# A graph layer whose gathers pace it: the small tiles of layer two moved in among the large ones

## The chip, the core and the metric

The kernel runs on one core of one Trainium2 chip. The metric is the device time of one execution in microseconds (us), lower is better. A core has five engines with an instruction queue each, which run side by side and meet only at semaphores: PE (TensorE, matmuls), DVE (VectorE), ACT (ScalarE), POOL (GpSimd, which here also issues the indirect gathers) and SP (which issues plain DMAs).

## The reference

A spline convolution network on a graph of 3125 nodes and 100000 edges. Each edge has three coordinates; on each a degree-1 spline with 5 knots gives two non-zero weights, so an edge has 8 weights among 125 kernel matrices. Three such layers follow one another; the second, which is what changes, takes 64 features per node to 64:

```python
def spline_conv(x, row, col, basis, idx, W, b):
    z = jnp.einsum('ni,kio->nko', x, W).reshape(N * K, Fout)     # K = 125
    gathered = z[col[:, None] * K + idx]
    msg = jnp.einsum('es,eso->eo', basis, gathered)
    out = jax.ops.segment_sum(msg, row, num_segments=N)
    deg = jax.ops.segment_sum(jnp.ones_like(msg[:, 0]), row, num_segments=N)
    return out / jnp.maximum(deg, 1.0)[:, None] + b

h = elu(spline_conv(ones, row, col, basis, idx, stn1_w, stn1_b))
h = elu(spline_conv(h, row, col, basis, idx, stn2_w, stn2_b))    # layer two
h = elu(h @ stn3_w + stn3_b);  t = h @ stn4_w + stn4_b
new_pseudo = clip(pseudo + t[col] - t[row], 0, 1)                # layer three uses these
return layernorm(x + spline_conv(x, row, col, basis2, idx2, conv_w, conv_b))
```

## The kernel before

The program first sorts the edges into slots by their row node (`place_edges`), runs layer one, then layer two (`conv`), a small dense stage, layer three (`last_conv`) and the final normalization. Only `conv` and two lines of its caller change.

Nodes stand in 25 blocks of 128. A block has 32 tiles of 128 edge slots ("near" tiles: 32 slots for each node). Edges that do not fit go to overflow rounds of 8 small tiles each (the code calls them `over_round`, `o`, `r`); here 13 rounds are used.

In `conv`, PAIRS = 12 pairs of blocks are worked in a loop, block 24 alone after it, and a round of small tiles follows each pair and the lone block. One block is a half of a pair:

- POOL gathers the 96 features of every edge from `table` in DRAM, one indirect DMA per tile (lines 1322, 1332): 32 for a half into one of the two buffers of `feat`, 8 for a round into the one buffer of `feat_o`. Before a half it waits until the half before the last is used up; before a round, until the round before it is used up (line 1328). Each tile list is first copied as indices (lines 1319, 1329).
- DVE makes the spline weights: the hats of a half (`hats`, lines 558 to 568), their products (line 1101), and per unit of 4 tiles the 125 weights (`basis`, line 1109). For a small tile it makes `basis_o` and `apart_o` (lines 1133, 1137).
- ACT copies the 32 input features to `x_part` (line 1182, once per 8 tiles, after the gathers of that part have landed), spreads the 64 hidden features of a unit into block-diagonal form (`apart`, line 1188, four copies) and copies the result of PE from PSUM into `agg` (line 1196; line 1214 for a small tile).
- PE multiplies a unit (line 1248), after both halves weighs the pair with 128 matmuls (`weigh`, line 1257) and turns the sums (line 1264). Then come the 8 small tiles (line 1286), a weighing of their own, a turn, and the matmuls that add the round to the rows of all blocks (line 1295), whose PSUM tile `add_ps` is `agg_ps` itself, the tile of the units.
- SP stores `x_part` and `x_part_o` to DRAM for layer three.

Every engine runs its instructions in the order written; the loop bodies are `half`, `half`, `rows`, `over_round`. After the lone block and its round, `each_round` steps over the rounds that are not used, and the block of code ends for all engines together.

Of the kernel before, what the change touches and what calls it, by code (L numbers as in the profile page):

```python
# [4 lines left out]
F32 = mybir.dt.float32  # L5
# [7 lines left out]
P = 128  # L13
# [63 lines left out]
def spline_net(nc, x, src, dst, attr, w1, b1, w2, b2, w3, b3, w4, b4, wc, bc, out):  # L77
    with ExitStack() as ctx:
# [48 lines left out]
        with ExitStack() as c2:  # L127
            extra = sb("extra2", [P, NT, FH], F32, c2)
            conv(nc, sb, ps, sem, held, rec, hat_consts, of_block, of_half, iota, ident, rounds, blocks, extra, hid, ov_lo, ov_hi, w2, table, x_slots)
            finish(nc, sb, sem, (*node_sems, 2), blocks, extra, inv_degree, bt2, FH, hid, "two")  # L130
# [906 lines left out]
def conv(nc, sb, ps, sem, held, rec, hat_consts, of_block, of_half, iota, ident, rounds, blocks, extra, hid, ov_lo, ov_hi, weights, table, x_slots):  # L1037
# [6 lines left out]
    R = 2  # L1044
    NH = NM // 2
    with ExitStack() as c:
        up, down = sb("up" + name, [P, TPB, D, KS], F32, c), sb("down" + name, [P, TPB, D, KS], F32, c)
        wt = sb("wt" + name, [K, F * F], F32, c)
        hat01 = sb("hat01" + name, [P, TPB, KS * KS], F32, c)
        up_o, down_o = sb("up_o" + name, [P, OT, D, KS], F32, c), sb("down_o" + name, [P, OT, D, KS], F32, c)  # L1050
        hat01_o, basis_o = sb("hat01_o" + name, [P, OT, KS * KS], F32, c), sb("basis_o" + name, [P, R, K], F32, c)
        basis = sb("basis" + name, [P, R, UT, K], F32, c)
        apart = sb("apart" + name, [P, R, UT, NQ, F], F32, c)
        apart_o = sb("apart_o" + name, [P, R, NH, F], F32, c)
# [3 lines left out]
        rows_t = sb("rows_t" + name, [2 * F, P], F32, c)  # L1058
# [4 lines left out]
        rows_ps = ps("rows_ps" + name, [P, 512], F32, c)  # L1063
        turned_ps = ps("turned_ps" + name, [P, 512], F32, c)
        add_ps = agg_ps[:, :, :].rearrange("p u n -> p (u n)")
        banks = [(b, min(b + 512 // F, NT)) for b in range(0, NT, 512 // F)]
        basis_ready, apart_ready, apart_clear, unit_done, unit_copied, rows_ready, rows_copied, turned, weights_in, s_dve = [sem(n + name) for n in (
            "basis_ready_", "apart_ready_", "apart_clear_", "unit_done_", "unit_copied_", "rows_ready_", "rows_copied_", "turned_", "weights_in_", "dve_h_")]
        o_unit_ready, o_tile_done, o_copied, o_rows_ready, o_rows_copied, o_turned, o_dve, o_spread, o_add_done, o_added = [
            sem("o_" + n + name) for n in ("unit_ready_", "tile_done_", "copied_", "rows_ready_", "rows_copied_", "turned_", "dve_",  # L1070
                                           "spread_", "add_done_", "added_")]
        PARTS = 4
        came = [[sem(f"came{u}_{h}_{name}") for h in range(PARTS)] for u in range(2)]
        O_PARTS = 2
        o_came = [sem(f"o_came{h}_{name}") for h in range(O_PARTS)]
# [3 lines left out]
        o_x_ready, o_x_free, o_x_stored, o_index_ready = [sem("o_" + n) for n in ("x_ready", "x_free", "x_stored", "index_ready")]  # L1079
        block = c.enter_context(nc.Block())  # L1080

        @block.vector
        def _(dve):
            ch, och = Chain(nc.vector, s_dve), Chain(nc.vector, o_dve)
            nc.vector.memset(apart[:, :, :, :, :], 0.0).then_inc(apart_clear, 1)
            dve.sem_inc(basis_ready, 1)
            dve.sem_inc(o_unit_ready, 1)
            used = used_rounds(dve, rounds)
            nc.vector.memset(extra[:, :, :], 0.0)
            ch.did(nc.vector.memset(up[:, :, :, :], 0.0))  # L1090

            def half(it, u):

                c = it * 2 + u
                e = bass.ds(c * TPB, TPB)
                ch.need((s_dve, ch.now()))
                dve.wait_ge(basis_ready, c * NU + 1)
                t = hats(ch, rec[:, e, A0:A0 + D], [P, TPB, D, KS], hat_consts, up, down, up, rec[:, e, ROW])
                hat = up
                ch.need(t)  # L1100
                t = ch.did(nc.vector.tensor_tensor(hat01[:, :, :].rearrange("p t (a b) -> p t a b", a=KS),
                                                   hat[:, :, 0, :].unsqueeze(3).to_broadcast([P, TPB, KS, KS]),
                                                   hat[:, :, 1, :].unsqueeze(2).to_broadcast([P, TPB, KS, KS]),
                                                   ALU.mult))
                ch.need(t)
                for i in range(NU):
                    ts = slice(i * UT, (i + 1) * UT)
                    dve.wait_ge(unit_done, c * NU + i + 1)
                    nc.vector.tensor_tensor(basis[:, i % R].rearrange("p t (a b) -> p t a b", b=KS),  # L1109
                                                   hat01[:, ts, :].unsqueeze(3).to_broadcast([P, UT, KS * KS, KS]),  # L1110
                                                   hat[:, ts, 2, :].unsqueeze(2).to_broadcast([P, UT, KS * KS, KS]),
                                                   ALU.mult).then_inc(basis_ready, 1)

            ostart, oper = och.n, HATS + 3

            def over_round(o):

                och.turn(ostart, o, oper)
                e = bass.ds(o * OT + BASE, OT)
# [9 lines left out]
                for j in range(OT):  # L1129
                    if j % (OT // O_PARTS) == 0:  # L1130
                        dve.wait_ge(o_came[j // (OT // O_PARTS)], (o + 1) * (16 * OT // O_PARTS))
# [1020 lines left out]
```

## Time and profile before

| | us |
|---|---|
| median of 3 runs | 3454.33 |
| lowest and highest of them | 3449.43, 3456.05 |
| the profiled execution, its own time | 3458.66 |
| its span, first to last instruction | 3456.8 |
| PE busy | 2161.1 (63%) |
| POOL busy | 2139.7 (62%) |
| DVE busy | 1647.1 (48%) |
| ACT busy | 1415.9 (41%) |

The span is 1.9 us shorter than the execution's own time. Busy shares over the whole span say little here, because the stages follow one another and each has its own limit; layer two lies between 1475 and 2793 us of the span, and has to be read by itself. DMA-issuing instructions of SP are not counted as busy; the indirect DMAs of POOL are shown with the time in which POOL makes them.

### The profile page before, as it was taken

What the parts mean: (1) busy time and instruction counts of PE and PEld (TensorE: products, weight loads), DVE (VectorE), ACT (ScalarE), POOL (GpSimd) and SP (SyncE); (2) the same over time, 40 slices, a digit from 0 to 9 for tenths busy, and PEclk for the clock granted to TensorE, in tenths of its full rate; (3) what the DMA queues carried; (4) which work ended last, traced back from release to release, by engine and by line L of the source; (5) the groups of instructions that cost most, each with busy time, mean ns of one, the idle gap of its engine ahead of it and who ended that gap; (6) DMA issues with size and microseconds to landing.
All of it is one profiled execution on the core that took longest, in us unless ns stands there. A gap on an engine that the chain in (4) does not pass through costs nothing. (4 is left out here: it accounts for less than half of the span.)

```text
span 3456.8 us, 65583 instructions
## 1 busy us (share of the span) xinstructions
PE 2161.1 (63%) x21627; PEld 1805.8 (52%) x21627; DVE 1647.1 (48%) x4309; ACT 1415.9 (41%) x2487; POOL 2139.7 (62%) x2135
## 2 busy tenths in 40 slices
PE   3364544535443199737776667776766747888886
PEld 2364534535343198425554545555555535777775
DVE  9864444434443285522323333323233337777775
ACT  6242322223221011034465565445555415666664
POOL 0177777777777532067777777777777115777772
PEclk9965666665655556768899989999998957999998
DMA  2000000000000100022222222212222102222221
GB/s 89 1 3 3 3 3 3 3 3 3 3 3 3 29 17 0 0 72 46 50 51 49 51 50 44 51 45 51 49 47 49 15 15 24 28 28 28 28 28 19
DMA packets 217879, 93.94 MB, mean 27 GB/s; under 512 B 195283, under 2 KB 198638, under 8 KB 217578
## 3 DMA queue, kind: packets, MB, share of 16 engines
q0 software_dynamic: 63904, 47.85, 8.3%
q1 hardware_dynamic: 153666, 42.88, 5.6%
q10 hardware_dynamic: 260, 2.56, 0.2%
q8 instruction: 30, 0.49, 0.1%
q14 instruction: 19, 0.16, 0.0%
HBM read 68.52 MB, written 25.00 MB: 27 GB/s over the span
## 5 line engine op out<-in xcount | busy, mean ns | idle before, releaser
L540 POOL DMA_INDIRECT slots<-record,slot_i x784 | 761.5, 971 | 404.3 <-issue 246.6
L1322 POOL DMA_INDIRECT feattwo<-table,index x800 | 794.1, 993 | 256.0 <-issue 236.1
L1248 PE MATMUL agg_pstwo<-aparttwo,basistwo 128*125 128x256 f32 x1600 | 447.3, 433 | 331.2 <-ACT aparttwo L1188 228.1
L1248 PEld LDWEIGHTS agg_pstwo<-aparttwo,basistwo 128*125 128x125 f32 x1600 | 329.5, 215 | 445.6 <-issue 391.6
L410 PE MATMUL row_bc<-ident,col_row 128*128 128x128 f32 x791 | 162.5, 369 | 444.0 <-ACT col_lo_b L382 442.8
L1548 POOL DMA_INDIRECT t_far<-t_nodes,t_index x296 | 361.6, 1222 | 90.2 <-issue 90.2
L410 PEld LDWEIGHTS row_bc<-ident,col_row 128*128 128x128 f32 x791 | 135.8, 201 | 448.9 <-issue 448.2
L1109 DVE TENSOR_TENSOR basistwo<-hat01two,uptwo 128x500 f32<-128x500 f32 x200 | 134.7, 683 | 405.2 <-PE agg_pstwo L1248 404.3
L1188 ACT COPY aparttwo<-feattwo 32x256 f32<-32x256 f32 x800 | 320.9, 401 | 9.6
L381 ACT COPY col_row<-row 128x7 f32 (+1 forms) x113 | 22.3, 197 | 698.5 <-DVE junk L473 651.7
L1196 ACT COPY aggtwo<-agg_pstwo 125x1024 f32<-125x1024 f32 x200 | 202.4, 1012 | 249.1 <-PE agg_pstwo L1248 245.6
L1257 PEld LDWEIGHTS rows_pstwo<-aggtwo,wttwo 125*64 125x64 f32 x6656 | 274.0, 137 | 46.6 <-issue 46.6
L1257 PE MATMUL rows_pstwo<-aggtwo,wttwo 125*64 125x64 f32 (+1 forms) x6656 | 278.3, 246 | 31.2 <-ACT aggtwo L1214 15.6
L423 PE MATMUL lookup<-places,hot_t 128*128 128x50 f32 x1568 | 266.4, 338 | 35.9 <-ACT hot_t L398 35.9
L423 PEld LDWEIGHTS lookup<-places,hot_t 128*128 128x128 f32 x1568 | 257.0, 255 | 43.4 <-issue 41.4
L1916 PE MATMUL agg_ps<-apart,basis 128*125 128x128 f32 x1600 | 221.2, 297 | 61.6 <-DVE basis L1665 61.4
L1916 PEld LDWEIGHTS agg_ps<-apart,basis 128*125 128x125 f32 x1600 | 204.7, 207 | 65.8 <-issue 64.7
L473 DVE SCALAR_TENSOR_TENSOR junk<-row_bc,col_row,lower 128x128 bf16<-128x128 f32 x784 | 220.9, 346 | 0.0
L796 PE MATMUL sum_ps<-hat 128*25 128x20 f32 (+1 forms) x1824 | 97.2, 220 | 131.1 <-POOL hat L764 124.1
L524 DVE TENSOR_TENSOR slot_i<-part,near 128x28 int32<-128x28 f32 x28 | 5.3, 188 | 335.8 <-SPq L549 335.7
L796 PEld LDWEIGHTS sum_ps<-hat 128*25 128x25 f32 x1824 | 94.9, 136 | 134.2 <-issue 134.0
L1792 ACT COPY agg<-agg_ps 125x1024 f32<-125x1024 f32 x100 | 101.1, 1011 | 139.5 <-PE agg_ps L1916 139.0
(318 smaller groups left out, 3804.9 us busy)
## 6 DMA issues: line engine op xcount, KB each, us to landing
feattwo<-table,index POOLq DMA_INDIRECT x800, 2.5
x_slots<-x_part SPq DMA_DIRECT2D x25, 512.0 KB, 2.9
apart<-x_slots SPq DMA_DIRECT2D x400, 32.0 KB
slots<-record,slot_i POOLq DMA_INDIRECT x784, 2.1
slots<-zeros SPq DMA_DIRECT2D x1, 5544.0 KB, 20.8
t_far<-t_nodes,t_index POOLq DMA_INDIRECT x296
apart_o<-x_slots SPq DMA_DIRECT2D x208, 8.0 KB
rec<-slots SPq DMA_DIRECT2D x12, 224.0 KB, 2.5
```

The source lines that it names most:

```text
L410: nc.tensor.transpose(row_bc[:, u, j, 0:EP], col_row[:, u, j:j + 1].to_broadcast([EP, P]), ident[:EP, :EP])
L423: last = nc.tensor.matmul(lookup[:EP, u, j * 2 * NT:(j + 1) * 2 * NT], hot_t[:, u, j, 0:EP], places[:, u, j].rearrange("p w h -> p (w h)") ...
L473: last = nc.vector.scalar_tensor_tensor(out=junk[:, j, 0:EP], in0=row_bc[:EP, v, j, 0:EP], scalar=col_row[:, v, j:j + 1], in1=lower[:EP, 0 ...
L540: pool.indirect_dma_start(slots, bass.IndirectOffsetOnAxis(ap=slot_i[:, u, j:j + 1], axis=0), record[:, u, j, :], None).then_inc(sent[u], 16)
L796: last = nc.tensor.matmul(sum_ps[0:KS * KS, v, h, jj * n:(jj + 1) * n], hat01[:, v, j, :], hat2[:, v, j * n:(j + 1) * n], start=True, stop ...
L1188: last = nc.scalar.copy(apart[k, i % R, :, q, :], feat[k, u, i * UT:(i + 1) * UT, 0:F])
L1196: nc.scalar.copy(agg[:, :, u, :].rearrange("p f (q t) -> p f q t", q=NQ)[:, :, :, i * UT:(i + 1) * UT], agg_ps[:K, i % 2, :].rearrange("p ...
L1248: last = nc.tensor.matmul(agg_ps[:K, i % 2, j * NQ * F:(j + 1) * NQ * F], basis[:, i % R, j, :], apart[:, i % R, j].rearrange("p q f -> p ...
L1257: last = nc.tensor.matmul(rows_ps[u * F:(u + 1) * F, 0:P // 2 if lone else P], wt[:, f * F:(f + 1) * F], of, start=(f == 0), stop=(f == F ...
L1322: pool.indirect_dma_start(feat[:, u, j, :], None, table, bass.IndirectOffsetOnAxis(ap=index[:, u, j:j + 1], axis=0)).then_inc(came[u][j * ...
L1548: pool.indirect_dma_start(t_far[:, j, :], None, t_nodes, bass.IndirectOffsetOnAxis(ap=t_index[:, j:j + 1], axis=0)).then_inc(t_came, 16)
L1916: last = nc.tensor.matmul(agg_ps[:K, at % 2, j * NQ * F:(j + 1) * NQ * F], basis[:, i % R, j, :], apart[:, i % R, j].rearrange("p q f -> p ...
```

## The change

`conv` is written anew with the same sums in another order.

- The lone block 24 and the last round are worked first, before the loop (`first(LONE)`); the loop over the pairs ends the layer.
- The 8 small tiles of a round stand between the units of a pair's first half, in the order of the table `FIRST`. The gathers of the small tiles stand between the four parts of the half's gathers.
- Each block is weighed by itself (128 matmuls of 64 columns), and so is the round: three weighings a pair in place of two (one of them was 128 columns wide). The weighing of the round comes before units 6 and 7 of the first half.
- The adding matmuls have PSUM of their own (`add_ps`, two banks in turn) and run between units 1 and 2 of the second half; the sum is taken over in four steps.
- The turned round is copied to SBUF (`turned_ot`), and the instruction that spreads it over the blocks reads it from there and not from PSUM.
- The hats are made by `ramps`: four small instructions on the 3 coordinates and one wide difference, for the 32 near and 8 small tiles together, in place of five wide instructions.

```diff
-            with pe.Fori(0, PAIRS) as it:
-                for u in range(2):
-                    half(it, u)
-                rows(it, False)
-                over_round(it)
-            half(PAIRS, 0)
-            rows(PAIRS, True)
-            over_round(PAIRS)
+    FIRST = [("u", 0), ("u", 1), ("r", 0), ("r", 1), ("u", 2), ("u", 3), ("r", 2), ("r", 3), ("u", 4), ("u", 5),
+             ("r", 4), ("r", 5), ("r", 6), ("r", 7), ("u", 6), ("u", 7)]
...
+        add_ps = ps("add_ps" + name, [P, 2, 512], F32, c)
...
+def ramps(ch, parts, knee, up):
+    v, ts = ch.eng, slice(parts[0][0].start, parts[-1][0].stop)
+    for to, at, _ in parts:
+        ch.did(v.tensor_scalar(knee[:, to, :, 1], at, 1.0, None, ALU.min))
+        ch.did(v.tensor_scalar(knee[:, to, :, 2], at, 1.0, 2.0, ALU.max, ALU.min))
+        ch.did(v.tensor_scalar(knee[:, to, :, 3], at, 2.0, 3.0, ALU.max, ALU.min))
+        t = ch.did(v.tensor_scalar(knee[:, to, :, 4], at, 3.0, None, ALU.max))
+    ch.need(t)
+    t = ch.did(v.scalar_tensor_tensor(out=up[:, ts], in0=knee[:, ts, :, 0:KS], scalar=1.0, in1=knee[:, ts, :, 1:KS + 1],
+                                      op0=ALU.add, op1=ALU.subtract))
+    ch.need(t)
+    for to, _, taken in parts:
+        t = ch.did(v.scalar_tensor_tensor(out=up[:, to, 0, :], ...))
+    return t
+
+def hat_pairs(ch, ts, up, hat01):
+    n = ts.stop - ts.start
+    return ch.did(ch.eng.tensor_tensor(hat01[:, ts, :].rearrange("p t (a b) -> p t a b", a=KS), ...))
...
+            def spread_out(ch, r):       # DVE
...
+                dve.wait_ge(o_turned_copied, r.round + 1)
+                nc.vector.tensor_tensor(spread[:, :, :], turned_ot[:, :].unsqueeze(1).to_broadcast([P, NT, F]),
                                         hi_o[:, :].unsqueeze(2).to_broadcast([P, NT, F]), ALU.mult).then_inc(o_spread, 1)
+                for n, (b0, b1) in enumerate(banks):
+                    dve.wait_ge(o_add_done, r.round * NB + n + 1)
+                    nc.vector.tensor_tensor(extra[:, b0:b1, :], extra[:, b0:b1, :], ...).then_inc(o_added, 1)
...
+            def rows_o(r):               # ACT
+                hold(act, o_rows_ready, r.round + 1, held["act"])
+                nc.scalar.copy(rows_ot[:, :], rows_o_ps).then_inc(o_rows_copied, 1)
...
+            def first(h):                # ACT
+                set_apart(h, 0)
+                for kind, i in FIRST:
+                    if kind == "u":
+                        if i + 1 < NU:
+                            set_apart(h, i + 1)
+                        take(h, i)
+                    else:
+                        take_mini(h, i)
+                        if i == OT - 1:
+                            rows_o(h)
+                x_mini(h)
+                turned_o(h)
+                rows(h)
...
+            first(LONE)                  # PE
+            add(LONE)
+            with pe.Fori(0, PAIRS) as it:
+                a, b = Half(it, 0), Half(it, 1)
+                first(a)
+                unit(b, 0)
+                unit(b, 1)
+                add(a)
+                for i in range(2, NU):
+                    unit(b, i)
+                rows(b)
...
+            def take_minis(r):           # POOL
+                hold(pool, o_x_ready, r.round + 1, held["pool"])
+                if r is not LONE:
+                    hold(pool, o_unit_ready, r.round * OT, held["pool"])
...
+            first(LONE)
+            with pool.Fori(0, PAIRS) as it:
+                first(Half(it, 0))
+                b = Half(it, 1)
+                take(b)
+                for p in range(PARTS):
+                    part(b, p)
```

POOL, the body of the loop over the pairs, before (`feattwo` is `feat`, `feat_otwo` is `feat_o`; a DMA row with x32 is 32 gathers of one tile each):

```order
L1319 COPY index<-rec 128x32
L1322 DMA feattwo<-table,index 128x96 x32
L73 ISA
L73 REGISTER_ALU
L1319 ISA
L1319 COPY index<-rec 128x32
L1322 DMA feattwo<-table,index 128x96 x32
L73 ISA
L73 REGISTER_ALU
L1329 ISA
L1329 COPY index_o<-rec 128x8
L1332 DMA feat_otwo<-table,index_o 128x96 x8
```

and the first half of the same loop's body now, from its first gathers on:

```order
L1486 DMA feattwo<-table,index 128x96 x8
L73 REGISTER_ALU
L73 ISA
L1494 ISA
L1494 COPY index_o<-rec 128x8
L1500 DMA feat_otwo<-table,index_o 128x96 x2
L1486 DMA feattwo<-table,index 128x96 x8
L1500 DMA feat_otwo<-table,index_o 128x96 x2
L1486 DMA feattwo<-table,index 128x96 x8
L1500 DMA feat_otwo<-table,index_o 128x96 x4
L1486 DMA feattwo<-table,index 128x96 x8
```

The 8 gathers of a round stood behind the 64 of a pair; they now stand behind each part of the first half, and their count is the same.

PE, in the loop over the pairs, the end of the second half, the weighing of the pair and the start of the small tiles, before (`aggtwo`, `wttwo` are the copied sums and the weights):

```order
L1248 MATMUL agg_pstwo<-aparttwo,basistwo 125x256 x4
L73 ISA
L1257 MATMUL rows_pstwo<-aggtwo,wttwo 64x128 x128
L73 REGISTER_ALU
L1264 MATMUL turned_pstwo<-ident,rows_ttwo 128x128
L73 ISA
L73 REGISTER_ALU
L1286 MATMUL agg_pstwo<-apart_otwo,basis_otwo 125x512 x2
```

and now, the end of a pair's first half, from the last small tile on:

```order
L1386 MATMUL agg_pstwo<-apart_otwo,basis_otwo 125x512 x2
L73 REGISTER_ALU
L1394 MATMUL rows_pstwo<-aggtwo,wttwo 64x64 x128
L73 REGISTER_ALU x3
L1376 MATMUL agg_pstwo<-aparttwo,basistwo 125x256 x4
L73 REGISTER_ALU x2
L1376 MATMUL agg_pstwo<-aparttwo,basistwo 125x256 x4
L73 REGISTER_ALU x2
L1402 MATMUL turned_pstwo<-ident,rows_ottwo 64x64 x2
L73 REGISTER_ALU
L1394 MATMUL rows_pstwo<-aggtwo,wttwo 64x64 x128
L1402 MATMUL turned_pstwo<-ident,rows_ttwo 64x64 x2
```

The small tiles' weighing has moved in front of the last two units of the first half, and that half is weighed without waiting for the second.

PE, what stands behind the loop over the pairs, before:

```order
L1248 MATMUL agg_pstwo<-aparttwo,basistwo 125x256 x32
L1257 MATMUL rows_pstwo<-aggtwo,wttwo 64x64 x128
L1267 MATMUL turned_pstwo<-ident,rows_ttwo 64x64 x2
L1286 MATMUL agg_pstwo<-apart_otwo,basis_otwo 125x512 x16
L1257 MATMUL rows_pstwo<-aggtwo,wttwo 64x64 x128
L1267 MATMUL turned_pstwo<-ident,rows_ttwo 64x64 x2
L1295 MATMUL agg_pstwo<-hid,hot_otwo 128x512 x3
L1295 MATMUL agg_pstwo<-hid,hot_otwo 128x64
```

and the last rows of the loop now, behind which nothing of layer two is left but the unused rounds:

```order
L1376 MATMUL agg_pstwo<-aparttwo,basistwo 125x256 x4
L73 REGISTER_ALU
L1394 MATMUL rows_pstwo<-aggtwo,wttwo 64x64 x128
L73 REGISTER_ALU
L1402 MATMUL turned_pstwo<-ident,rows_ttwo 64x64 x2
L1449 REGISTER_ALU
L1449 COMPARE_AND_BRANCH
```

The lone block and its round have moved from behind the loop to before it.

## Rows read from the trace of the kernel before

**Rows 1.** Groups of instructions, layer two, POOL: count, busy and mean ns, idle before.

```profile
L1322 POOL DMA_INDIRECT feattwo<-table,index x800 | 794.1, 993 | 256.0 <-issue 236.1 <-POOL index L1319 19.9
...
L1332 POOL DMA_INDIRECT feat_otwo<-table,index_o x104 | 103.3, 993 | 39.3 <-issue 29.0 <-POOL index_o L1329 10.3
...
L1319 POOL CAST index<-rec 128x32 int32 x24 | 7.6, 316 | 88.4 <-ACTq L1166 80.5 <-ACT aparttwo L1188 7.8
```

**Rows 2.** Waits of POOL, layer two: who for whom, us in total, times, longest.

```profile
POOL index L1319 <- ACTq L1166: 80.5, 1, 80.5
POOL index_o L1329 <- ACT x_part_o L1221: 21.8, 1, 21.8
...
POOL index L1319 <- ACT aparttwo L1188: 12.7, 4, 4.9
```

**Rows 3.** Timeline (start, us, engine, line, idle before): layer two's start and end.

```profile
1475.35 1.76 DVE L1085 MEMSET aparttwo<- 128x2048 f32 x1 [6.49 <-PEq L1000]
...
1477.45 0.23 POOL L1319 CAST index<-rec 128x32 int32 x1 [80.51 <-ACTq L1166]
...
2714.44 1.02 POOL L1332 DMA_INDIRECT feat_otwo<-table,index_o  x1 [0.31 <-issue]
...
2775.75 1.82 DVE L1144 TENSOR_TENSOR extra<-extra,agg_pstwo 128x1600 f32<-128x1600 f32 x1 [3.17 <-PE agg_pstwo L1295]
2792.90 1.82 DVE L952 TENSOR_TENSOR node_two<-blocks,extra 128x1600 f32<-128x1600 f32 x1 [15.33 <-PEq L1046]
```

**Rows 4.** Timeline: a unit, both widths of weighing, two small tiles.

```profile
1505.10 1.64 ACT L1188 COPY aparttwo<-feattwo 32x256 f32<-32x256 f32 x4
...
1506.77 1.01 ACT L1196 COPY aggtwo<-agg_pstwo 125x1024 f32<-125x1024 f32 x1
...
1507.04 1.96 PE L1248 MATMUL agg_pstwo<-aparttwo,basistwo 128*125 128x256 f32 x8 [0.74 <-ACT aparttwo L1188]
...
1575.45 14.19 PE L1257 MATMUL rows_pstwo<-aggtwo,wttwo 125*64 125x128 f32 x256 [1.19 <-ACT aggtwo L1196]
...
1591.86 1.93 ACT L1214 COPY aggtwo<-agg_pstwo 125x1024 f32<-125x1024 f32 x2 [0.92 <-PE agg_pstwo L1286]
...
2743.40 7.69 PE L1257 MATMUL rows_pstwo<-aggtwo,wttwo 125*64 125x64 f32 x256 [1.19 <-ACT aggtwo L1196]
```

**Rows 5.** Timeline: the first block, a part's last gather and the units behind it.

```profile
1508.86 0.94 POOL L1322 DMA_INDIRECT feattwo<-table,index  x1 [0.30 <-issue]
...
1511.29 0.40 ACT L1182 COPY x_part<-feattwo 128x256 f32<-128x256 f32 x1 [3.51 <-DMA feattwo<-table,index]
...
1513.53 6.40 PE L1248 MATMUL agg_pstwo<-aparttwo,basistwo 128*125 128x256 f32 x16 [4.53 <-ACT aparttwo L1188]
...
1517.32 1.01 ACT L1196 COPY aggtwo<-agg_pstwo 125x1024 f32<-125x1024 f32 x1 [1.38 <-PE agg_pstwo L1248]
```

**Rows 6.** Windows: PE, PEld, DVE, ACT, POOL busy; then PEclk, DMA share, GB/s.

```profile
1484.00:1524.00 40.00, 16.45 (x49) 12.41 (x49) 8.59 (x14) 17.93 (x38) 30.37 (x32) 0.67 0.28 73
...
1700.00:1800.00 100.00, 70.92 (x693) 52.42 (x689) 32.22 (x58) 53.87 (x102) 75.99 (x78) 0.91 0.21 49
```

**Rows 7.** Timeline: gathers beside DVE instructions, layers two (16..) and three (30..).

```profile
1609.93 1.82 DVE L1141 TENSOR_TENSOR hid<-turned_pstwo,hi_otwo 128x1600 f32<-128x1600 f32 x1 [11.53 <-PE turned_pstwo L1267]
...
1611.20 0.94 POOL L1322 DMA_INDIRECT feattwo<-table,index  x1 [0.30 <-issue]
...
1620.41 0.66 DVE L558 TENSOR_TENSOR uptwo<-rec,up_c 128x480 f32<-128x480 f32 x1 [0.87 <-DVE extra L1144]
1620.68 1.21 POOL L1322 DMA_INDIRECT feattwo<-table,index  x1 [0.30 <-issue]
...
3055.04 0.27 DVE L1625 TENSOR_SCALAR moved<-moved 128x216 f32<-128x216 f32 x1
...
3060.25 2.03 DVE L1640 TENSOR_TENSOR hat<-up 128x1800 f32<-128x1800 f32 x1
...
3061.23 1.88 POOL L1548 DMA_INDIRECT t_far<-t_nodes,t_index  x1 [0.30 <-issue]
```

More of the change, by code:

```diff
@@ new lines, in prepare @@
+            def prepare(h):
+                ch.need((s_dve, ch.now()))
+                if h is not LONE:
+                    dve.wait_ge(basis_ready, h.turn * NU)
+                    if not h.second:
+                        dve.wait_ge(o_unit_ready, h.round * OT)
+                parts = [from_rec(near, bass.ds(h.block * TPB, TPB))]
+                if not h.second:
+                    parts.append(from_rec(far, bass.ds(h.o * OT + BASE, OT)))
+                ch.need(ramps(ch, parts, knee, up))
+                ch.need(hat_pairs(ch, slice(0, TPB if h.second else TPB + OT), up, hat01))
@@ L1252, in weigh, with unit @@
-            def weigh(lone):
+            def unit(h, i):
+                at = (i if h.second else POS["u", i]) % 2
+                hold(pe, basis_ready, h.turn * NU + i + 1, held["pe"])
+                hold(pe, apart_ready, h.turn * NU + (NU + i + 1), held["pe"])
+                hold(pe, agg_copied, h.user(i) + 1, held["pe"])
+                for j in range(UT):
+                    last = nc.tensor.matmul(agg_ps[:K, at, j * NQ * F:(j + 1) * NQ * F], basis[:, i % 2, j, :],
+                                            apart[:, i % 2, j].rearrange("p q f -> p (q f)"), start=True, stop=True)
+                last.then_inc(agg_done, 1)
@@ L1259, in weigh, with turn @@
                 return last
[L1261 to L1264 removed]
+            def turn(to, rows):
                 for u in range(2):
                     k = slice(u * F, (u + 1) * F)
[L1267 to L1269 removed]
@@ new lines, in add, with first @@
+            def add(r):
+                hold(pe, o_spread, r.round + 1, held["pe"])
+                for n, (b0, b1) in enumerate(banks):
+                    hold(pe, o_added, r.round * NB + n + 1, held["pe"])
+                    nc.tensor.matmul(add_ps[:, n % 2, 0:(b1 - b0) * F], hot_o[:, :],
+                                     spread[:, b0:b1, :].rearrange("p t f -> p (t f)"), start=True, stop=True).then_inc(o_add_done, 1)
+            def first(h):
+                for kind, i in FIRST:
+                    if kind == "u":
+                        unit(h, i)
+                    else:
+                        mini(h, i)
+                        if i == OT - 1:
+                            weigh_o(h)
+                turn_o(h, h.turn + 1)
+                rows(h)
@@ L1298, in over_round @@
[L1298 to L1307 removed]
+                    mini(r, j)
+                weigh_o(r)
+                turn_o(r, NT + 1)
+                add(r)
+                hold(pe, o_turned_copied, r.round + 1, held["pe"])
@@ L1335, in _, with take @@
-            with pool.Fori(0, PAIRS) as it:
-                for u in range(2):
-                    half(it, u)
-                over_round(it)
-            half(PAIRS, 0)
-            over_round(PAIRS)
+            def take(h):
+                if h is not LONE:
+                    hold(pool, apart_ready, h.turn * NU, held["pool"])
+                    hold(pool, x_ready, h.turn, held["pool"])
+                nc.gpsimd.tensor_copy(index[:, h.feat, :], rec[:, bass.ds(h.block * TPB, TPB), COL]).then_inc(index_ready, 1)
+                hold(pool, index_ready, h.turn + 1, held["pool"])
```

442 lines of the change are left out of this document (238 added, 204 removed).

## The prediction

> **What bounds layer two now.** I read four views in this order. The groups of instructions of POOL give what a gather costs: 904 of them (800 and 104), 0.993 us each on average, and about 0.30 us between two that is charged to nobody ("issue", 236.1 us over the 800) [rows 1]. So POOL can issue one every 1.288 us and no faster. The waits of POOL say how much of the layer it stood still: after its first instruction only 21.8 us for `x_part_o` and 12.7 us for used-up halves, 34.5 us together; the 80.5 us are the time before the layer [rows 2]. The timeline at both ends closes the account [rows 3]: POOL starts at 1477.45 and its last gather ends at 2714.44 + 1.02 = 2715.46, a stretch of 1238.0 us; less the 34.5 that is 1203.5 us of work that only POOL can do. DVE's last sum ends at 2775.75 + 1.82 = 2777.57, so 62.1 us of the layer come after the last gather. Then 15.3 us pass until `node_two`, with PE's instruction queue as the last to arrive. The reader is to see that POOL is the bound for 97% of its stretch, and that PE, DVE and ACT matter at two places: where they keep POOL waiting, and behind the last gather.
>
> The changed kernel issues the same 904 gathers and the same 38 index copies. The gain can only come out of the 34.5, the 62.1 and the start.
>
> **The start.** POOL's first copy waits until ACT has seen DVE's first memset end (1475.35 + 1.76 = 1477.11) [rows 3]. The new code lets POOL start without it. I take -1.5 us; the ends are 0 and -2.1 (1477.45 - 1475.35).
>
> **Does the rest keep POOL's pace?** A pair costs POOL 72 x 1.288 + 3 index copies at (0.32 + 0.8) = 96 us [rows 1]. The longest other queue is ACT. Per pair: 16 units at 1.64 + 1.01 [rows 4] = 42.4; 8 copies to `x_part` at 0.40 [rows 5] = 3.2; 8 small tiles at 1.93 / 2 [rows 4] = 7.7; three weighings, behind each of which ACT stands, at 7.69 + 1.19 [rows 4] = 26.6; the small copies and the hand-overs between engines I put at 8, an estimate from the 0.5 to 1.2 us that such a hand-over shows. Sum 88 us. That is under 96, so I take POOL as the bound throughout; the margin of 8 us is what the first rival is about. Weighing three times costs PE 3 x 7.69 = 23.1 a pair where the two of before cost 14.19 + 7.69 = 21.9 [rows 4]: 1.2 us more, hidden under the gathers. The other moved parts (`ramps`, `prepare`, the adding matmuls, SP's stores, which are the same 38) lie beside gathers too and cost nothing while the 8 us last.
>
> **POOL's waits.** With two buffers of `feat`, half t needs half t-2 used up, which has one whole half of gathers (32 x 1.288 = 41 us or more) to happen; ACT's last use of a first half comes about 20 us after its last part has landed. So the 12.7 go. `feat_o` has one buffer: the round of a pair must be used up when POOL is one part into the next pair. A whole second half lies between, except once: the lone block is followed directly by the first pair. There POOL arrives 1.1 + 8 x 1.288 = 11.4 us after the lone block's last gather, while ACT still has to see the part land (1.5: 1508.86 + 0.94 to 1511.29 [rows 5]), copy and spread it (0.4 + 1.64), take a unit (1.01), take four small tiles (4 x 1.2 with hand-overs), wait for the round's weighing (8.9), spread once more (1.64) and take two units (about 4): 24 us. So one wait of 13 us, in which nothing is queued on POOL but gathers, and everybody waits for those. Ends: 0 and 25 (the weighing at half speed, +8, and a slow unit or two). 13 - 34.5 = -21.5 us.
>
> **The tail.** The last thing gathered is now part 3 of the last second half. With no lag: landing 1.5, copies and spreads up to the last unit 0.4 + 1.64 + 1.01 + 1.64, the unit 0.27 + 1.96, its copy 1.01, weighing 1.19 + 7.69, a turn and two small copies 1.5: 20 us. But ACT comes late to that half: behind the landing of the first half's last part it has 1.64 + 0.4 + 1.01 + 4.8 + 8.9 + 1.64 + 4 and then the first half's own weighing and copies, 10.4, together 33; the 8 units of the second half take 8 x 2.9 = 23 and its weighing 10.4; the gathers between the two landings take 32 x 1.288 + 1.1 = 42.3. So 1.5 + 33 + 23 + 10.4 - 42.3 = 26 us, and 1 for the adding matmuls in between: 27. Ends: 20, and 45 (both weighings at half speed, 2 x 7.7, and slow units). 27 - 62.1 = -35.1 us. PE is again the last to step over the unused rounds, so the 15.3 us stay; the trace has no other such place, and I leave 5 us either way for it.
>
> **The gathers themselves.** Their count is fixed, their length is not. A gather that starts while DVE runs an instruction with two inputs in SBUF is longer: 1.21 in place of 0.94 beside the hats (L558), 1.88 beside L1640 in layer three; beside L1141, which reads one input from PSUM, it is 0.94 [rows 7]. (993 - 944) ns x 904 = 44 us of layer two is this, with 944 the undisturbed 0.94. Of it the new code takes away a part and adds another. Away: 25 chains of five wide hats become one wide instruction each; a chain meets one or two gathers at 0.3 to 0.46 each, I take 0.5 x 25 and half of it back: -7. Added: 13 times the spread of the round now reads both inputs from SBUF for 1.82 us, longer than the distance of two gathers, so it always meets one; between the 0.27 of the first row and the 0.94 of L1640, which is as long, I take 1.1 because every start inside it is held to its end: +14. Added too: 152 narrow instructions of `ramps` (12 a pair, 8 for the lone block), nearest row 0.27 us for 216 elements; they come back to back, I take +3. Sum +10, ends -15 and +30.
>
> The Trainium skill, "SBUF — State Buffer", section "Who interferes with whom", says that an instruction with two SBUF inputs contends with GpSimd's reads, but infers that making DMA descriptors is not held by it. By that inference the spread would cost nothing and the sum below would be 14 us lower. The trace does not agree: the gathers of 1.21 and 1.88 us are such a case [rows 7].
>
> **Sum.** -1.5 - 21.5 - 35.1 + 10 = -48 us. The profiled execution took 3458.66 us, 4.3 more than the median; 3458.66 - 48 = 3410.6, and against the median 3454.33 - 48 = **3406 us**. All low ends together: -2 - 34.5 - 42 - 15 - 5 = -99; all high ends: 0 - 9.5 - 17 + 30 + 5 = +8.
>
> **Rivals.**
>
> 1. *PE's clock makes the layer slower.* For the whole layer PE would now get its units as parts land, 10 us apart, with pauses. Before, only the first block is like that, and there the granted clock is 0.67, against 0.91 later [rows 6]: after a pause of 4.5 us the first unit took 3.79 us (1513.53 to 1517.32) and not 1.96, which is 1.2 in place of 2.4 GHz [rows 4, 5]. If everything ran so, a pair would take 16 x 3.8 + 8 x 2 + 3 x 15.4 + 6 for adding = 129 us: (129 - 96) x 12 = 396 us more, 3800 us. If only the three weighings ran so, ACT's 88 become 111, and 12 x 15 = 180 more: 3586. It decides from 100 us a pair on (48 / 12 above 96). Against it: behind the slow units of that first block the weighing took 14.19 us, 55 ns for each of 256 steps of 128 columns, which is 2.4 GHz, and a PE that falls behind has no pauses left and speeds up. 6%. The Trainium skill, "TensorE: Matmul & The Clock Gate", section "HAM oscillation — how this bites in real kernels", warns of just this pattern, pieces of work between waits that each start at the low clock; the trace agrees for the units. By that rule alone the 3.8 us hold for the first unit of every part, which the gathers hide, and the sum stays.
> 2. *The gathers pay it back.* If each spread held a gather for 1.7 us and each narrow instruction for its whole 0.27: 22 + 41 - 7 = +56 in place of +10, a change of -2, 3452 us. For it: POOL is the bound, so every such us counts. Against: a gather needs DVE's side only for a part of its time, as 0.27 lost beside the 0.66 of L558 shows. 6%.
> 3. *Hand-overs fill the 8 us.* At 98 us a pair, 12 x 2 = 24 are lost: 3430 us. For it: ACT's queue holds the next spread behind the round's weighing. 14%.
> 4. *No wait at all and shorter gathers*: -1.5 - 34.5 - 35 - 5 = -76, 3378 us. 12%.
>
> **Chances and range.** Forecast (3386 to 3424) 62%, then as given. Differences under 0.2% (7 us) cannot be told from none here, as the three runs differ by that. Faster: 62 + 14 + 12 = 88, less 1 for the edge of rival 3: 0.87; same 0.06; slower 0.07. The range leaves out rival 1, half of rival 2 and the outer edge of rival 4: 3372 to 3442.
>
> **What would show it.** In the new profile: POOL's first copy about 1476; one wait of some 13 us on `index_o` (L1494) in the first pair and none later; 96 us from one pair to the next; mean gather 0.99 to 1.02 us with the long ones beside the spread; last gather near 2702 and the last copy to `blocks` 27 us behind. The prediction is wrong if POOL's waits on `apart` or `x_part` return in every pair (rival 1 or 3), or if the mean gather is over 1.04 us (rival 2).

## The result, and the profile after

| | before | after |
|---|---|---|
| median, us (4 runs each, side by side) | 3455.01 | 3409.87 |
| lowest and highest | 3449.43, 3456.05 | 3409.05, 3411.6 |
| profiled execution, its own time | 3458.66 | 3409.05 |
| layer two's last gather ends | 2715.46 | 2710.90 |
| from there to the last store into `blocks` or `extra` | 62.1 | 27.9 |
| from there to `node_two` | 15.33 | 6.78 |

The ratio is 0.9873, 95% interval 0.9856 to 0.989: 1.3% faster, 45 us. The forecast was 3406.

First the groups and waits of POOL after, the answer to [rows 1, 2] (groups: busy, mean ns, idle before; waits: us in total, times, longest):

```profile
L1486 POOL DMA_INDIRECT feattwo<-table,index x800 | 807.6, 1010 | 257.6 <-issue 237.5 <-POOL index L1480 20.1
...
L1500 POOL DMA_INDIRECT feat_otwo<-table,index_o x104 | 105.9, 1019 | 38.0 <-issue 27.4 <-POOL index_o L1494 10.3 <-ACT aparttwo L1286 0.3
```

```profile
POOL index L1480 <- POOLq L1000: 78.5, 1, 78.5
...
POOL index_o L1494 <- ACT x_part_o L1316: 15.0, 1, 15.0
```

One wait of 15.0 us is left where three rows stood. The gathers have become longer: 807.6 + 105.9 = 913.5 us against 897.4, so 16.1 us more for the same 904.

The timeline of after (start, us, engine, line, idle before) at the layer's start, at that wait in the first pair, and at the end, the answer to [rows 3]:

```profile
1474.65 1.76 DVE L1156 MEMSET aparttwo<- 128x2048 f32 x1 [6.49 <-PEq L1000]
1474.77 0.23 POOL L1480 CAST index<-rec 128x32 int32<-128x32 f32 x1 [78.49 <-POOLq L1000]
...
1554.46 1.61 POOL L1494 CAST index_o<-rec 128x8 int32 x1 [14.97 <-ACT x_part_o L1316]
...
2709.96 0.94 POOL L1486 DMA_INDIRECT feattwo<-table,index  x1 [0.31 <-issue]
...
2721.53 0.40 ACT L1277 COPY x_part<-feattwo 128x256 f32<-128x256 f32 x1
...
2737.53 0.21 ACT L1321 COPY rows_ttwo<-rows_pstwo 128x64 f32<-128x64 f32 x1 [7.95 <-PE rows_pstwo L1394]
2738.58 0.21 ACT L1323 COPY blocks<-turned_pstwo 128x64 f32 x1 [0.84 <-PE turned_pstwo L1402]
2745.57 1.82 DVE L952 TENSOR_TENSOR node_two<-blocks,extra 128x1600 f32<-128x1600 f32 x1 [22.03 <-PEq L1084]
```

POOL no longer waits for DVE's memset. In the tail ACT copies the last part at 2721.53, 10.6 us after its last gather ended, and without idle time ahead of it: it is ACT that is late, not the transfer. The whole account up to `node_two`, which starts 47.3 us earlier:

| step | predicted | measured | from |
|---|---|---|---|
| the layer begins earlier in the span | | -0.7 | 1474.65 against 1475.35 |
| POOL's start | -1.5 | -2.0 | 1474.77 against 1477.45, less 0.7 |
| POOL's waits | -21.5 | -19.5 | 15.0 against 34.5 |
| POOL's work | +10 | +17.6 | 1236.1 - 15.0 against 1203.5 |
| tail behind the last gather | -35.1 | -34.2 | 27.9 against 62.1 |
| gap up to `node_two` | 0 | -8.5 | 6.78 against 15.33 |

Two steps were off by 8 us each, in opposite directions: POOL's work and the gap. The experiments go after these two, after the wait that is left, and after the pace of the other engines. Each run is given with its ratio to the kernel before, timed beside it; runs of different groups are compared by these ratios.

### The profile page after: what moved, and what is told of

It reads as the page before. It is cut to its first block and busy times, and to the rows that moved or that the text cites. A ratio compares the mean times of both kernels' runs of the same rounds, so it can differ in the third digit from the quotient of the medians.

```text
span 3407.3 us, 72341 instructions
## 1 busy us (share of the span) xinstructions
PE 2161.5 (63%) x24783; PEld 1805.5 (53%) x24783; DVE 1592.7 (47%) x4323; ACT 1420.8 (42%) x2524; POOL 2156.6 (63%) x2135
## 5 line engine op out<-in xcount | busy, mean ns | idle before, releaser
L1486 POOL DMA_INDIRECT feattwo<-table,index x800 | 807.6, 1010 | 257.6 <-issue 237.5
L1394 PEld LDWEIGHTS rows_pstwo<-aggtwo,wttwo 125*64 125x64 f32 x9728 | 287.9, 138 | 60.3 <-issue 60.3
L1394 PE MATMUL rows_pstwo<-aggtwo,wttwo 125*64 125x64 f32 x9728 | 292.0, 222 | 41.9 <-ACT aggtwo L1292 26.4
L381 ACT COPY col_row<-row 128x7 f32 (+1 forms) x113 | 22.3, 197 | 697.8 <-DVE junk L473 650.9
L2106 PE MATMUL agg_ps<-apart,basis 128*125 128x128 f32 x1600 | 220.5, 297 | 62.1 <-DVE basis L1855 61.7
L1386 PE MATMUL agg_pstwo<-apart_otwo,basis_otwo 64*125 64x512 f32 x416 | 125.5, 698 | 78.3 <-ACT aggtwo L1292 75.5
```

What stands on the lines that cost most here:

```text
L1394: last = nc.tensor.matmul(to[u * F:(u + 1) * F, :], wt[:, f * F:(f + 1) * F], agg[:, f, of, u * H:(u + 1) * H], start=(f == 0), stop=(f == ...
L1486: pool.indirect_dma_start(feat[:, h.feat, j, :], None, table, bass.IndirectOffsetOnAxis(ap=index[:, h.feat, j:j + 1], axis=0)).then_inc(ca ...
L2106: last = nc.tensor.matmul(agg_ps[:K, at % 2, j * NQ * F:(j + 1) * NQ * F], basis[:, i % R, j, :], apart[:, i % R, j].rearrange("p q f -> p ...
```

## The experiments

**The spread from PSUM.** Of the 16.1 us, 15.7 lie at the gathers beside the spread, the instruction that writes `hid`: 12 of the 13 spreads hold one (the first holds the index copy of 1.61 us shown above). The edit:

```diff
-                dve.wait_ge(o_turned_copied, r.round + 1)
-                nc.vector.tensor_tensor(spread[:, :, :], turned_ot[:, :].unsqueeze(1).to_broadcast([P, NT, F]),
+                dve.wait_ge(o_turned, r.round + 1)
+                nc.vector.tensor_tensor(spread[:, :, :], turned_o_ps.unsqueeze(1).to_broadcast([P, NT, F]),
```

> The changed kernel with one edit: DVE spreads the round straight from PSUM instead of from the copy in SBUF, and ACT's copy goes. Theory (POOL's stretch sets the layer, and an instruction with two SBUF inputs holds the gather beside it): the 13 gathers beside the spread fall from 2.15 to 0.94 us, the mean gather by 0.016, and the time by 13 x 1.2 = 15 us, to 3395. Rival 1 (the length of the spread or its writing holds the gather, not where its input lies): the 13 gathers stay at about 2 us and the time at 3410. Rival 2 (what POOL saves comes back as waits, the other queues being as late): shorter gathers, but new waits of 15 us or a longer tail, 3410.

Measured: 3395.62 us, ratio 0.9827 (0.9813 to 0.9841), so 14 us less than after by the medians and 16 by the ratios, whose intervals do not meet. The timeline after and with this edit, at the spread of the second pair:

```profile
1719.46 1.83 DVE L1212 TENSOR_TENSOR hid<-turned_ottwo,hi_otwo 128x1600 f32<-128x1600 f32 x1 [0.68 <-ACT turned_ottwo L1309]
1719.82 2.29 POOL L1486 DMA_INDIRECT feattwo<-table,index  x1 [0.30 <-issue]
```

```profile
1717.51 1.82 DVE L1211 TENSOR_TENSOR hid<-turned_pstwo,hi_otwo 128x1600 f32<-128x1600 f32 x1
1718.50 0.94 POOL L1477 DMA_INDIRECT feattwo<-table,index  x1 [0.30 <-issue]
```

The spread is as long as before and writes the same tile; only its input has moved (and ACT's small copy is gone), and the gather beside it is back at 0.94. Rival 1 falls. Rival 2 holds for 3.6 us: the tail grew to 31.5, as with a faster POOL the other engines are further behind at the end.

**Own buffer for the lone block's pieces.**

```diff
-                hold(pool, o_x_ready, r.round + 1, held["pool"])
-                if r is not LONE:
-                    hold(pool, o_unit_ready, r.round * OT, held["pool"])
-                nc.gpsimd.tensor_copy(index_o[:, :], ...)
+                if r is not LONE:
+                    hold(pool, o_x_ready, r.round, held["pool"])
+                nc.gpsimd.tensor_copy(own(index_os, r)[:, :], ...)
```

> The changed kernel with one edit: the lone block's pieces have a buffer, an index and semaphores of their own (all 8 of that round are waited for as one), so POOL does not wait for them in the first pair. Theory: the one wait of 15.0 us goes and nothing takes its place, tail 28 us as before: 3395. Rival: ACT and PE are 15 us behind at that place and stay so; the wait comes back on the halves' buffers or in the tail, 3410.

The buffer lies in the tile `hid`, which the spread writes only later. Measured: 3391.11 us, ratio 0.9814 (0.9801 to 0.9827). POOL has no wait inside the layer any more, the tail is 30.1. The time fell by 18.8 us: the wait of 15.0 and, in this run's trace, gathers of 908.0 us in all, 5.5 less than after, against a tail 2.2 longer.

**The pieces behind the units.** Only the order of one table and of POOL's gathers changes:

```diff
-    FIRST = [("u", 0), ("u", 1), ("r", 0), ("r", 1), ("u", 2), ("u", 3), ("r", 2), ("r", 3), ...]
+    FIRST = [("u", i) for i in range(NU)] + [("r", j) for j in range(OT)]
```

> The changed kernel with one edit: a pair's piece tiles are gathered and taken behind the units of the first half, not among them. Theory: POOL comes to the first pair's pieces 31 us later, when the lone block's are long used up, so the wait of 15.0 us goes; ACT has at most the 33 us behind the first half that the prediction counted, now 24, so the tail is 21 to 28 us: 3388 to 3395. Rival (the order among the units is what keeps ACT in time): the round's weighing now stands right ahead of the first half's own, ACT comes late to every second half, POOL waits or the tail grows by 15 us or more: 3410 or above.

Measured: 3380.92 us, ratio 0.9785 (0.977 to 0.98): more than was expected. The wait is gone, the tail 25.5, and the gathers take 899.9 us in place of 913.5, though the spread reads SBUF as in the changed kernel. The timeline of this run at a spread:

```profile
1704.64 0.95 POOL L1485 DMA_INDIRECT feattwo<-table,index  x1 [0.30 <-issue]
1705.03 1.82 DVE L1211 TENSOR_TENSOR hid<-turned_ottwo,hi_otwo 128x1600 f32<-128x1600 f32 x1 [7.46 <-ACT turned_ottwo L1308]
1705.89 1.77 POOL L1485 DMA_INDIRECT feattwo<-table,index  x1 [0.30 <-issue]
```

A gather under way when the spread begins is not touched; the next one starts inside the spread and ends 0.81 us after it (1707.66 against 1706.85). In the changed kernel it ends 0.82 us after it too (1722.11 against 1721.29), but starts 0.5 us earlier and so loses more. All 25 such gathers of the two runs (12 and 13), which start 0.15 to 1.13 us into the spread, end 0.81 to 0.82 us behind it. A gather is not slowed, it is held to the end of the instruction, and what that costs is set by when it arrives.

The spread is 5.9 of the 13.6 us saved. The rest shows when what every gather takes over 0.944 us is put down to one DVE instruction, the last that ended while the gather ran and at least 0.75 us before its end (us, layer two, worked out from the timelines; the last two columns belong to runs below):

| beside | before | changed | pieces behind | wide hats | both edits |
|---|---|---|---|---|---|
| hats and their products | 13.5 | 13.9 | 14.5 | 13.0 | 14.2 |
| `basis` of the units | 22.3 | 18.6 | 16.4 | 23.4 | 20.9 |
| `apart_o`, `basis_o` of the small tiles | 8.1 | 11.2 | 3.6 | 10.1 | 5.7 |
| the spread | 0 | 15.7 | 9.8 | 16.5 | 0 |
| all others | 0.2 | 0.8 | 2.2 | 0.7 | 0.8 |

With the pieces behind the units, 7.6 us less are lost beside the small tiles. How much of such a shift is chance is not known: two kernels with the same loop, the one before and that without its unused rounds (below), differ by 2.8 us in the sum.

**Half of the gathers left out.** This shows the pace of the other engines by themselves.

```diff
-                for j in range(p * TPB // PARTS, (p + 1) * TPB // PARTS):
+                for j in range(p * TPB // PARTS, p * TPB // PARTS + TPB // PARTS // 2):
```

> The changed kernel with half of the gathers of each part left out (the other half of the rows is zero): POOL needs (32 + 8) x 1.29 + 3.4 = 55 us a pair, so the other queues set the pace. Theory (the prediction's sum): ACT needs 88 us a pair, the time is about 12 x 8 = 96 us less, 3314. Rival (hand-overs fill the margin): 94 to 96 us a pair, 3390 to 3410. Rival (PE at the low clock): over 100 us a pair, above 3450.

Measured: 3361.24 us in one run, in none of the three forecasts. From pair to pair ACT's stores into `blocks` are 94.9 us apart (97.2 in the changed kernel), so the margin under POOL's pace is 2.3 us and not 8. That is the pace of the second forecast; the time is shorter still because the lone block (14 us) and the first pair (11 us) go faster too. POOL's wait, and ACT's from 1600 to 2600 us, some 10.5 pairs:

```profile
POOL index L1482 <- ACT aparttwo L1288: 399.0, 22, 33.5
```

```profile
ACT rows_ttwo L1323 <- PE rows_pstwo L1396: 145.1, 19, 7.9
ACT aggtwo L1294 <- PE agg_pstwo L1378: 135.0, 54, 4.8
ACT rows_ottwo L1306 <- PE rows_pstwo L1396: 79.5, 10, 7.9
ACT rows_ttwo L1323 <- issue: 23.8, 3, 7.9
ACT blocks L1325 <- PE turned_pstwo L1404: 18.4, 22, 0.9
ACT aggtwo L1300 <- PE agg_pstwo L1388: 17.0, 40, 0.5
```

Behind the weighings ACT stands (145.1 + 23.8 + 79.5) / 10.5 = 24 us a pair, about as predicted (26.6); in the other hand-overs (135.0 + 18.4 + 17.0) / 10.5 = 16, where the prediction estimated 8. Most of it is the 135.0, in 54 waits of 2.5 us: units that come late from PE. Some of them stand at the end of PE's loop, as here:

```profile
2114.95 0.33 PE L1404 MATMUL turned_pstwo<-ident,rows_ttwo 64*64 64x64 f32 x4 [0.63 <-ACT rows_ttwo L1323]
2119.39 6.13 PE L1378 MATMUL agg_pstwo<-aparttwo,basistwo 128*125 128x256 f32 x16 [4.11 <-issue]
```

PE waits 4.1 us for nothing but its own queue (in 3 of 11 turns; in the others ACT's spread ends the pause, after 4.6 to 4.8 us), and then the two units take 6.13 us in place of 2 x 1.96; over the first of them the granted clock was 0.50.

**The wide hats again**, in place of the ramps:

```diff
-                ch.need(ramps(ch, parts, knee, up))
+                for to, at, taken in parts:
+                    t = hats(ch, at, [P, to.stop - to.start, D, KS], hat_consts, up[:, to], down[:, to], up[:, to], taken)
+                ch.need(t)
```

> The changed kernel with one part undone: in place of the narrow ramps DVE runs the five wide hats of before for each set of tiles. The prediction counted -7 us for the wide hats that go and +3 for the narrow instructions that come, so undoing it would cost 4 us: 3414. Theory now (in the trace of the changed kernel the gathers beside the ramps are as much longer as those beside the old hats were): no change, 3410 within 3. Rival (the ramps hold more gathers than the hats did, which is why the gathers grew by 16 and not by 10): 3400 to 3404.

Measured: 3413.46 us, ratio 0.9876 (0.9861 to 0.9891) beside 0.9873 of the change. The times cannot tell 4 us from nothing; the rival with 6 to 10 us the other way falls. The gathers took 917.0 us, 3.5 more than in the changed kernel, but not for the hats: beside the hats and their products the wide form lost 13.0 us and the ramps 13.9, and what grew lies beside the units (table above), hardly more than the 2.8 us by which two runs of one loop differ. So the net -4 of the prediction is not borne out; the trace shows no gain from the ramps.

**Both: spread from PSUM and pieces behind.**

> The spread from PSUM and the pieces behind the units together. If POOL alone sets the layer: in the kernel with the pieces behind, 26 gathers beside the spread are 9.8 us too long in all, so 3381 - 10 = 3371. If the other queues, which need 95.7 us a pair with half of the gathers left out, are the nearer bound: POOL waits or the tail grows by what is saved, 3376 to 3381.

Measured: 3374.55 us (3371.04 to 3378.65), ratio 0.9767 (0.9754 to 0.978), the lowest ratio of the kernels here and 35 us under the changed one. It lies between the two expectations. Its interval meets that of the pieces behind alone, so the times do not show that the second edit adds to the first. POOL's waits on ACT come to 1.5 us and the tail to 23.5, so the other queues do not hold it; the gathers take 894.8 us, 5.1 less and not 9.8, as those beside units and small tiles became longer by 6.6.

**The weighing in one piece**, on top of both edits, and on the kernel with half of the gathers:

```diff
-                    for u in range(2):
-                        last = nc.tensor.matmul(to[u * F:(u + 1) * F, :], wt[:, f * F:(f + 1) * F], agg[:, f, of, u * H:(u + 1) * H], ...)
+                    last = nc.tensor.matmul(to, wt[:, f * F:(f + 1) * F], agg[:, f, of, :], ...)
```

> As the run with both edits, and the weighing is issued in one piece of 128 columns per step instead of two of 64 (half as many matmuls, each of them twice as wide). Theory (PE's jump back at the loop's end takes 3.9 us because the body is too long to be held, as the body of the kernel before was not): with 384 matmul records less a pair the jump is back at 0.2 us, the other queues have some 6 us more room a pair, the tail behind the last gather is 3 to 6 us shorter: 3371 - 5 = 3366. Rival (the jump does not hang on the length of the body): it stays at 3.9 us, and the time at that of the run with both edits less 0.6 for the last weighing.

> Half of the gathers left out as before (the other half of the rows is zero), and the weighing issued in one piece of 128 columns per step. There the other queues set the pace: 95.7 us a pair with the weighing in two pieces, of which 3.9 is the jump at the end of PE's loop and about 2 the slow units after that pause. Theory (length of the body): 95.7 - 3.7 - 2 - 3 x 0.6 = 88 us a pair. Rival (jump not changed by the length): 95.7 - 1.8 = 94 us a pair.

Measured: 3615.41 us, ratio 1.0465 (1.0451 to 1.048), and 3596.06 in one run with 112.9 us a pair. Both expectations of the time failed, but the jump did what the theory said. The jumps of PE's loop over the pairs (ns: shortest, median, longest), after and with whole weighings:

```profile
L1449 PEldq COMPARE_BRANCH  x12: 79/3948/4107, 1670.2 to 2738.2; - x12
```

```profile
L1435 PEldq COMPARE_BRANCH  x12: 76/208/208, 1689.9 to 2947.1; - x12
```

The packets of the instruction queue over the whole execution (packets, MB, share), before, after and with whole weighings, tell that the long jumps fetch code: 11 of them come with 111 packets more.

```profile
q8 instruction: 30, 0.49, 0.1%
```

```profile
q8 instruction: 141, 2.31, 0.3%
```

```profile
q8 instruction: 25, 0.41, 0.0%
```

What a weighing takes there:

```profile
2017.09 14.16 PE L1384 MATMUL rows_pstwo<-aggtwo,wttwo 125*64 125x128 f32 x128 [1.19 <-ACT aggtwo L1290]
```

128 matmul records of 128 columns (two for each matmul in the code) take 14.16 us where 256 of 64 take 7.69, both at a granted clock of 1.00. Before, 256 records of 128 columns took 14.19 [rows 4], also at 1.00: there the matmuls wrote the two halves of the output partitions in turn, as the 64-wide ones do. So two matmuls that write different halves run side by side, and the expectation, whose 0.6 us a weighing is 7.69 less half of the 14.19, missed that one block in one piece has no partner. Three weighings cost 3 x 6.5 = 19.4 us more a pair; 94.9 + 19.4 = 114.3 against 112.9 measured, so the short jump gave back only some 1.4 us of its 3.7. ACT prepares the next two units for most of that time anyway, and with half of the gathers PE's pause at that place fell from between 4.1 and 4.8 us to 3.1:

```profile
2138.03 5.38 PE L1378 MATMUL agg_pstwo<-aparttwo,basistwo 128*125 128x256 f32 x16 [3.14 <-ACT aparttwo L1288]
```

**The single block behind the pairs**, as before the change:

```diff
-            first(LONE)
-            add(LONE)
             with pe.Fori(0, PAIRS) as it:
...
                 rows(b)
+            first(LONE)
+            add(LONE)
```

> The changed kernel with one part undone: the single block is taken behind the pairs as before the change (the counts of the semaphores start as if it had been taken). Theory (POOL waits for the single block's pieces only because the first pair follows it at once, and the tail is short because ACT, PE and DVE keep up with the parts, whichever block is last): the wait of 15 us goes, and ACT's 28 us behind the last pair plus 54 of its own work on the single block, less the 53.7 us of its gathers, leave a tail of 28 to 32 us: 3395 to 3400. Rival (it is the order of the blocks that shortened the tail): the tail is back at some 60 us, 3410 - 15 + 34 = 3429.

Measured: 3404.97 us, ratio 0.9862 (0.9844 to 0.988). POOL has no wait, its last gather ends 16.3 us earlier, and the tail is 39.1 (expected 28 to 32), no longer the 62.1 of before. The tail of this run:

```profile
2693.65 0.94 POOL L1498 DMA_INDIRECT feattwo<-table,index  x1 [0.30 <-issue]
...
2729.93 0.21 ACT L1331 COPY blocks<-turned_pstwo 128x64 f32<-128x64 f32 x1 [0.75 <-PE turned_pstwo L1414]
...
2732.89 0.82 DVE L1218 TENSOR_TENSOR extra<-extra,add_pstwo 128x512 f32<-128x512 f32 x2 [0.42 <-PE add_pstwo L1444]
2740.49 1.82 DVE L952 TENSOR_TENSOR node_two<-blocks,extra 128x1600 f32<-128x1600 f32 x1 [6.79 <-PEq L1084]
```

`node_two` starts 5.1 us earlier than in the changed kernel. So taking the single block first cost about what it gave: 11 us of tail won, 15 of waiting paid. The times (interval against interval) do not separate the two orders. What shortened the tail from 62.1 to 39.1 is the rest of the rewriting; no run here separates its parts.

**Without the unused rounds**, in the changed kernel and in the one before; left out on every engine:

```diff
-            each_round(pe, used, PAIRS + 1, LATER - 1, 17, over_round)
```

> The changed kernel without the code of layer two for rounds beyond the 13th on all five engines (the data use 13, so it is only stepped over). Theory (the time behind the layer's last copy is that of PE's ten jumps over that code, the longest of them 3.3 us, in which instructions are fetched): the gap of 6.8 us up to the first sum of node_two shrinks to 1 to 2 us, time some 5 us less, 3405. Rival (the gap is the barrier's or the next stage's): it stays between 6 and 7 us.

> The kernel before without that code of layer two. Theory: its gap of 15.3 us, in which PE's longest jump took 7.4, shrinks to 1 to 2 us as in the changed kernel, time some 14 us less, about 3440; then the 8.5 us by which the gap fell with the change are PE's jumps alone. Rival: the gap stays near 15, or remains some 8 us longer than in the changed kernel without the code.

Measured, one run each: 3403.62 and 3437.85 us, gaps of 0.32 and 0.53. The end of the layer in the kernel before, without them, the answer to the last of [rows 3]:

```profile
2773.61 1.82 DVE L1143 TENSOR_TENSOR extra<-extra,agg_pstwo 128x1600 f32<-128x1600 f32 x1 [3.17 <-PE agg_pstwo L1290]
2775.97 1.82 DVE L952 TENSOR_TENSOR node_two<-blocks,extra 128x1600 f32<-128x1600 f32 x1 [0.53 <-PEq L1046]
```

Both gaps were the jumps. The records of PE's ten jumps in the gap, before and after:

```profile
L584 PEldq COMPARE_BRANCH  x10: 86/224/7388, 2778.0 to 2792.5; - x10
```

```profile
L584 PEldq COMPARE_BRANCH  x10: 86/224/3337, 2738.5 to 2745.1; - x10
```

Before, the first of the ten took 3.77 us and the third 7.39; after, only the first is long. In the gap the instruction queue moved 5 packets before and 2 after, and none where the code is left out.

**One jump in place of ten**, on top of both edits:

```diff
-            each_round(pe, used, PAIRS + 1, LATER - 1, 17, over_round)
+            with pe.If(used > PAIRS + 1):
+                each_round(pe, used, PAIRS + 1, LATER - 1, 17, over_round)
```

> The spread from PSUM and the pieces behind the units, and on PE a single test ahead of the later rounds, so that it passes over them in one jump and not in ten. Theory (without that code the gap was 0.3 us, so all of the 6.8 are the jumps, and the longest of them took 3.3 to 3.4): the gap falls to 3.4 to 4 us, 3374.5 - 3 = 3371.5. Rival (the fetch comes with the first jump alone and is longer when it goes further): gap 6 to 7 us, 3374.5.

Measured: 3374.17 us (3369.57 to 3376.64), ratio 0.9777 (0.9763 to 0.979). The gap is 3.33 us, one jump of 3316 ns with one packet on the instruction queue; in the times 3 us cannot be seen, and against the kernel before this one is not told apart from the run with both edits.

## Why the prediction came out right

- **What bounds the layer: right.** What was taken from POOL's stretch came back as time, but for what the tail grew by: of 17 us for the spread 14 came back, of 21 for the wait (with the shorter gathers that came with it) 19, and of 28 for the order, where the tail shrank, 29. With the single block last it was 5 of 16, as the tail grew by 11.
- **POOL's waits: right.** One wait in the first pair, 15.0 for 13. The prediction saw why; that another place for the pieces would avoid it, it did not ask.
- **The tail: right in size and cause** (27 for 27.9): ACT late to the last half, and the weighing that nothing hides.
- **The gathers: mis-sized.** +17.6 us for +10. The spread is 15.7 of it (predicted 14), and its mechanism stood there: a gather that starts inside is held to the end. The 1.1 us taken for each spread did not lie between the rows of 0.27 and 0.94 that it was said to lie between; the measured 15.7 / 13 = 1.2 bears out the reason given for it and not the rows. The terms that failed are the hats' -7 and the ramps' +3: together +0.4 and not -4. In no term were the small tiles (+3.1) and the units (-3.7), which cancel, and 1.5 in the index copies and between the gathers.
- **The gap: the step "the 15.3 us stay" failed.** It named PE as the last to step over the rounds, but took the time as fixed. It is instruction fetch behind jumps: two long jumps of 3.8 and 7.4 us became one of 3.3, and 5 packets became 2. Why the changed code needs fewer fetches there, no run shows. The two errors of 8 us cancelled, so that the median came within 4 us of the forecast is luck; without it the result would have been 3418, still within the range.
- **The other engines' pace: 94.9 us and not 88.** The estimate of 8 us for hand-overs should have been 16. The third rival (hand-overs fill the margin) came within 2.3 us a pair of deciding. The low clock of the first rival showed only at units behind a pause of PE (17 of the 200 took over 3.6 us, all with 0.50 granted; every weighing took 7.7), hidden under the gathers; the window over the pairs (columns as in [rows 6], which it answers) has 0.92:

```profile
1600.00:2700.00 1100.00, 815.60 (x10976) 614.89 (x10976) 314.27 (x654) 602.20 (x1155) 833.99 (x849) 0.92 0.20 51
```

## What to carry to other kernels

Where one queue paces a stage, look for what holds each of its instructions and not only for its waits: moving one input of one DVE instruction out of PSUM cost 14 us here. An order that shares a single buffer should put the reuse as far apart as it can; here moving the eight small tiles behind the eight units won 29 us, about half of it the wait, where taking the lone block first won none that the times can show. Before a layer's end is costed, look at what its slowest sequencer does after the last useful instruction.

## What the runs showed of the hardware

- **A loop that is too long for PE fetches its code each time.** With 3 x 256 + 16 x 8 + 8 x 4 + 8 + 12 = 948 matmul records a pair (each with a weight load beside it) the jump back took 3.9 us; with 686 before and 558 with whole weighings 0.21. With PE's waits and registers the traces record 2048, 1488 and 1268 instructions from one jump back to the next; where between 1488 and 2048 the limit lies, no run shows. The Trainium skill, "Runtime: NRT & Kernel Launch", section "Instruction fetch mechanics", gives PE room for 2048 instructions and says that a taken branch to a target outside the two pages of code at hand (256 instructions each) must wait for a fetch. The trace fits the 2048; it does not fit two pages, as the body of 1488 jumps back in 0.21 us.
- **A gather that starts inside the spread, when both its inputs are in SBUF, ends 0.81 to 0.82 us behind it,** in 25 of 25 cases; with an input from PSUM it takes 0.94 as if alone. Beside the shorter `basis` (0.68 us) the edges show: a gather that starts in its first 0.04 us or its last 0.1 us mostly takes 0.94 too.
- **Two 64-wide matmuls on the two halves of the output run at once:** 7.69 against 14.16 us for a weighing. The Trainium skill, "TensorEngine Tiling (Array Packing)", section "Theoretical Speedup", gives up to 2 for a dimension of 64; the trace shows 1.84.
